# Evictions of a transposed token tile put ahead of the next tile's statistics and normalisation, in the first stage of a fused attention and feed-forward kernel

### What is the reference?

```python
xn = _layernorm(x)                              # x: 4 x 2048 x 2048
nq  = _rmsnorm(xn @ w_cq, q_norm_w)             # 2048 -> 1536
nkv = _rmsnorm(xn @ w_ckv, kv_norm_w)           # 2048 -> 512
k_rope = xn @ w_k_rope                          # 2048 -> 64
...                                             # causal attention, 16 heads, from nq, nkv, k_rope
s = out @ w_proj
g = _silu(gelu_lookup(xn @ W1.T) @ W2.T)
return x + s * g
```

### Which lines change?

On VectorE each `t_low` of the loop is issued before the `stats` beside it, and on ScalarE each `t_high` before the `norm_x` of the next tile. For the odd tile `t_high` also moves ahead of the third key copy `c_copy(g, 2)`. `norm` and `norm_k` keep their places, and TensorE's list is the same. The tiles 0 to 3, ahead of the loop, are not touched.

```diff
 # VectorE
         for g in range(1, 8):
             if g < 7:
+                t_low(2 * g + 2)
                 stats(2 * g + 3)
-                t_low(2 * g + 2)
             if g:
                 norm(g - 1)
             if g < 7:
+                t_low(2 * g + 3)
                 if 2 * g + 4 < 16:
                     stats(2 * g + 4)
-                t_low(2 * g + 3)
             sums(g)
             kr_low(g)
 # ScalarE
         for g in range(1, 8):
             if g < 7:
+                t_high(2 * g + 2)
                 norm_x(2 * g + 3)
-                t_high(2 * g + 2)
             if g:
                 norm_k(g - 1)
             c_copy(g, 0)
             c_copy(g, 1)
+            if g < 7:
+                t_high(2 * g + 3)
             if 2 * g + 4 < 16:
                 norm_x(2 * g + 4)
             c_copy(g, 2)
-            if g < 7:
-                t_high(2 * g + 3)
             c_copy(g, 3)
             squares(g)
             kr_high(g)
```

### What does the profiler show before the change?

How to read it: one execution, slowest core, us unless ns; L and a number is a source line. 1 busy time by engine, 2 the same in 40 slices (tenths; PEclk the granted TensorE clock), 3 DMA queues, 4 the chain that set the end, 5 groups by cost and what they waited for, 6 DMA issues and landing times.

```text
span 4128.4 us, 71379 instructions; the slowest of 8 cores (4117.7 to 4128.4 us)
## 1 busy us (share of the span) xinstructions
PE 3914.8 (95%) x27348; PEld 2454.9 (59%) x27348; DVE 1828.7 (44%) x3189; ACT 948.9 (23%) x1780; POOL 1176.3 (28%) x984
## 2 busy tenths in 40 slices
PE   7889999997999999989999999998989898989999
PEld 5775444444666666656666666566566656564444
DVE  4431026633444444434444444365655565663221
ACT  5331112211111111121111111244444444432000
POOL 2103345431111111111111111144544454554221
PEclk8999999998999999999999999999999999999999
DMA  5213336543444444465444444601111111124762
GB/s 168 71 45 75 77 83 173 118 112 66 82 82 82 82 82 82 82 159 100 81 82 82 82 82 82 169 24 35 30 35 29 35 29 35 29 51 117 194 153 82
DMA packets 134955, 346.81 MB, mean 84 GB/s; under 512 B 16480, under 2 KB 37216, under 8 KB 132448
## 3 DMA queue, kind: packets, MB, share of 16 engines
q0 software_dynamic: 72064, 196.12, 25.5%
q1 hardware_dynamic: 62560, 146.13, 11.7%
HBM read 454.38 MB, written 50.33 MB: 122 GB/s over the span
## 4 chain that ended last, share of the span: by engine, by line
PE 87%; issue 3%; DMA 3%; DVE 2%; POOL 2%; ACT 2%; SPq 0%; DVEq 0%; ACTq 0%; POOLq 0%
PE pb L873 10%; PE pb L874 10%; PE pb L838 9%; PE pb L839 9%; PE pb L724 9%; PE pb L726 9%; PE pb L725 9%; PE pb L933 3%; PE pb L977 2%; PE pb L978 2%; PE pb L979 2%; POOL heap L673 2%; PE pb L950 2%; PE pb L951 2%; PE pb L952 2%
## 5 line engine op out<-in xcount | busy, mean ns | idle before, releaser
L724 PE MATMUL pb<-heap 128*128 128x512 bf16 (+2 forms) x2880 | 817.9, 302 | 5.9 <-DVE heap L1129 2.3
L838 PE MATMUL pb<-heap 128*128 128x256 f16 x3584 | 790.5, 273 | 29.6 <-DVE heap L1215 13.3
L725 PE MATMUL pb<-heap 128*128 128x512 bf16 (+2 forms) x2880 | 817.4, 301 | 0.0
L726 PE MATMUL pb<-heap 128*128 128x512 bf16 (+2 forms) x2880 | 816.7, 301 | 0.0
L839 PE MATMUL pb<-heap 128*128 128x256 f16 x3584 | 790.4, 273 | 0.0
L873 PE MATMUL pb<-heap 128*128 128x512 f16 x2048 | 777.9, 380 | 7.3 <-DVE heap L1243 7.3
L874 PE MATMUL pb<-heap 128*128 128x512 f16 x2048 | 777.9, 380 | 0.0
L673 POOL TENSOR_SCALAR heap<-heap 128x256 bf16<-128x256 f32 (+7 forms) x128 | 406.9, 3179 | 560.4 <-PE pb L933 470.1
L1246 DVE TENSOR_TENSOR heap<-heap,pb 128x512 f32<-128x512 f32 x480 | 324.7, 686 | 362.8 <-PE pb L874 362.8
L633 POOL TENSOR_TENSOR heap<-heap 128x1024 f16<-128x1024 f32 x64 | 135.7, 2120 | 1113.2 <-ACT heap L1506 1113.2
L838 PEld LDWEIGHTS pb<-heap 128*128 128x128 f16 x3584 | 351.9, 98 | 79.2 <-issue 31.0
(11 more groups left out here) (136 smaller groups left out, 4771.5 us busy)
## 6 DMA issues: line engine op xcount, KB each, us to landing
heap<-w POOLq DMA_DIRECT2D x256, 512.0 KB, 9.3
heap<-wdq SPq DMA_DIRECT2D x48, 384.0 KB, 3.7
heap<-wpr SPq DMA_DIRECT2D x64, 256.0 KB, 3.4
heap<-xall SPq DMA_DIRECT2D x15, 1024.0 KB, 5.9
heap<-wcq SPq DMA_DIRECT2D x24, 512.0 KB, 4.7
heap<-xall SPq DMA_DIRECT2D x36, 256.0 KB, 9.5
heap<-wdq POOLq DMA_DIRECT2D x48, 192.0 KB, 4.6
qD<-heap POOLq DMA_DIRECT2D x32, 256.0 KB, 4.8
```

The costliest lines, as they stand in the source:

```text
L724: e.matmul(o, wh, xh, start=first, stop=False)
L725: e.matmul(o, wh, xl, start=False, stop=False)
L726: return e.matmul(o, wl, xh, start=False, stop=last)
L838: e.matmul(pp(i), w1_t(p, sl, j), tv(v, 0, j), start=(j == 0), stop=False)
```

### What were the times without the change?

| what | value |
|---|---|
| time, 3 runs | 4126.5, 4518.15 and 4652.52 us |
| profiled execution | 4130.02 us, span 4128.4 us on the slowest core (4117.7 to 4128.4 over the 8) |
| TensorE busy, whole span | 3914.8 us (95%) |
| 100 to 150 us: TensorE, VectorE, ScalarE busy | 44.14, 21.59, 16.63 us, granted clock 0.90 |
| 200 to 250 us: the same | 41.92, 21.86, 19.58 us, granted clock 0.90 |
| 300 to 350 us: TensorE busy | 50.00 us, granted clock 1.00 |
| one matmul of `C` at full clock, on the chain that ended last | 0.11 us |

### What did the forecast say?

The prediction took TensorE to bound the stage, 45 of every 50 us busy. Six even tiles at 3.3 us each gain 20 us, odd tiles nothing: 4126.5 less 20 is about 4107 us, range 4092 to 4128.

### Faster or slower?

Run time stayed within half a per cent, down by 0.31%.

The kernel with the change takes 4117.73 us (median of 11 runs) against 4129.02 us before (median of 11). The ratio of the times is 0.9969, with a 95% interval of 0.9957 to 0.9982: about 12.8 us less, and between 7 and 18 by the interval. Each of the five kernels had runs that took 2.5 to 16% longer at a lower granted clock, and the ratios leave these out; the third experiment's interval is wide because one of the three runs of the kernel before that it is compared with took 4182.43 us, the others 4128.16 and 4131.6.

The account below looks back on a forecast made before the run.

Parts of the forecast that it names:

- 20 for the even tiles: Six even tiles in the loop: 2.2 us less wait and 1.1 us from the clock, 3.3 us each, 20 in all.
- That mechanism: Even tiles: the fourth transposes wait for the first bank, evicted only after the next tile's normalisation; wait shrinks from 2.80 us.
- A small sum in it: Even tiles: first bank free 0.5 + 0.6 + 0.7 us after the transposes start, leaving a wait of some 0.6 us.
- no gain there, no loss: Odd tiles in the loop: the fourth group of transposes still waits about 3 us, as before.
- reached the end, as was forecast: Stage after the loop: it keeps TensorE busy, so the 20 us gain should reach the kernel's end.
- the key scaling of the group before, queued behind the odd tile's normalisation: Odd tiles: normalisation ends at 11 us, key scaling and copies follow, eviction at about 17; wait about 3 us.

Follow-up runs that it names:

- third experiment: The full change plus the previous group's key scaling moved behind the odd evictions on ScalarE and VectorE, against the kernel before: ratio 0.987 (0.9698 to 1.0041).

### Why was the prediction right in direction, and too large?

**The main cause of the gain.** TensorE transposes a token tile in four groups through three PSUM banks, so the fourth group waits until ScalarE and VectorE have emptied the first bank. Before, both normalised the next tile first. With the change the even tiles' wait fell from 2.80 us (5.51 in the first pair) to 0.76: over six tiles from 19.5 to 4.6 us, a gain of 14.9. The half clock behind it went too: TensorE's own work from the even fourth group to the odd one took 15.1, 14.3, 14.4, 12.9, 14.2 and 14.3 us in the six groups before and 12.85 or 12.86 after, 8.1 us less over the six (granted clock 0.86 to 0.95 before, 0.96 to 1.00 after). Together that is 23 us, where the prediction had 20 for the even tiles. That mechanism and that term held. A small sum in it did not: it put the first bank free 0.5 + 0.6 + 0.7 us after the transposes start, and as three groups run for 1.47 us that would leave a wait of 0.3 us, not the 0.6 that it used. The three steps took 0.61, 0.61 and 0.70 us, with 0.3 us of gaps between them, and so the wait is 0.76. (TensorE was also busy for 42 and 44 of 50 us in the two stretches of the table before, where the prediction read 45.)

**What was mis-sized.** The prediction said of the odd tiles that they would wait about 3 us, as before: "no gain there, no loss". After, they do wait 3.3 to 3.5 us. But it took the wait of the middle pairs for all six. Before, the odd waits were 1.99, 3.06, 2.96, 3.85, 3.16 and 0.76 us, 15.8 together; after, 20.6. The last odd tile had no tile to be normalised behind it and waited 0.76 us; with the change it waits 3.45, and 2.7 us more go to the low clock behind it: from its fourth group to the last sum of squares of the keys TensorE needs 61.3 us instead of 58.6, without a wait in either. So the odd tiles, put at nothing, gave back 4.8 and 2.7 us, and 23.0 less 7.5 is 15.5 us on this core; its last sum of squares came 15.5 us earlier. The mean of the eight cores is 14.2. Most of that reached the end, as was forecast: the whole kernel gained 12.8 us (7 to 18 by the interval) of the forecast 20, and took 4117.73 us, inside the forecast range of 4092 to 4128.

**Why the odd wait stayed.** The prediction put it to the key scaling of the group before, queued behind the odd tile's normalisation. In its numbers that held to within half a microsecond, counted from the start of the even transposes: normalisation ending at 11 us (11.15 measured), odd transposes at 14 (13.6), odd evictions at 17 (16.9). It is shown by a run: with that scaling alone moved behind the odd evictions the odd wait fell to 0.76 us, the last transpose came at about 251 us instead of 273, and the kernel took 4092.14 and 4094.42 us.

**What the prediction did not see.** It priced the odd tiles under both moves together, rightly, and gave neither move a price of its own. With the even tiles' evictions moved alone, the odd wait grew to 11.2 us and the kernel took 4157.01 us, ratio 1.0065 to before. With the odd tiles' alone, the odd wait was 0.76 us, and the ratio 0.9943, against 0.9969 for both, whose intervals overlap. The two moves thus work against each other in part. Moving the even evictions ahead takes 2.0 us out of each even wait (4.8 in the first pair), but starts the odd tile's statistics only behind them (at 108.75, 4.3 us after the even transposes; before, 4.0 us ahead of them), and so pushes the key scaling, and the odd evictions, back until the odd wait is 3.45 us again.

The chain of waits of the kernel after shows that what the odd fourth group waits for is one row of work on two engines (start, length, what):

```profile
105.18 0.61 ACT heap L1372
...
108.75 2.47 DVE heap L1043 x4
...
113.42 2.21 ACT heap L1360 x3
115.63 0.37 ACT heap L1398
...
116.09 1.76 DVE heap L1075
...
117.95 1.71 DVE heap L1079 x4
...
119.85 1.06 ACT heap L1403
...
121.08 0.92 DVE heap L1083
122.00 0.22 issue
122.22 0.70 DVE heap L1062
...
123.05 0.63 PE pb L735 x4
```

From the first eviction at 105.18 to the odd fourth group at 123.05 it takes 17.9 us, and no gap between two pieces of the chain is longer than 0.54 us. The odd tile's first three groups end at 119.6 (118.09 + 1.47), and the rest is the wait.

The Trainium skill, "PSUM — Partial Sum Buffer", section "Engine vs sequencer instructions", says that "ScalarE/VectorE/GpSimdE queues are strict FIFO". The traces agree: an eviction whose bank had long been filled stood behind whatever was issued ahead of it, and TensorE waited 11.2 us for it where the even move was made alone.

### What carries over to other kernels?

When an eviction is moved ahead of other work on an in-order engine, follow the work that was pushed back until it meets the next eviction; here it came back one tile later, behind the key scaling. What should stand last is the work that nobody needs soon: the key scaling of the group before was that work, and moving it behind the evictions brought the last transpose from about 273 to 251 us, though the even waits behind the first pair rose from 0.76 to between 1.38 and 1.91 us. And a wait is read for every turn of the loop, the first and last too, before it is multiplied by their number.

### What was not expected of the hardware?

The same wait does not cost the same clock. In the kernel before, five even tiles waited 2.79 or 2.80 us; behind four of these waits the fourth group took 1.09 us, behind the one that ended at 194.66 it took 0.63. With the odd evictions moved alone, two cores of one run had the same waits (19.3 and 19.2 us from 85 us on), but over 87 to 330 us core 1 was granted 0.97 of the clock and core 2 1.00, and the last transposes began at 271.9 and 261.2 us (4.4 us of that were there before, at the transposes that began at 92.07 and 87.62). Cores 5 and 7 were late like core 1, at 271.8 and 271.9 us; the other four began at 262.3 to 264.1. Core 1 and then core 2, columns as in the tables by stretch:

```profile
87.00:330.00 243.00, 223.70 (x1869) 188.82 (x1868) 98.56 (x177) 83.83 (x149) 28.11 (x35) 0.97 0.22 68
```

```profile
87.00:330.00 243.00, 223.61 (x1876) 186.21 (x1877) 104.09 (x184) 85.31 (x152) 27.87 (x35) 1.00 0.22 67
```

Both of TensorE's clock levels, 1.2 and 2.4 GHz, show in one group of four transposes behind such a wait: 1.09 us after 2.80 us of idling in the kernel before, 0.63 us after 2.94 us on core 2 here. The Trainium skill, "TensorE: Matmul & The Clock Gate", Part 1, says that "the default state is throttled, and activity releases the throttle". The runs agree as far as the clock was never low behind the 0.76 us waits shown here and was low behind five of the six waits of 3.3 to 3.5 us of the kernel after; a wait of just under 3 us went either way.
